# Fetching the own rows of sorted records during the node network, and adding the relation layer's result to them on chip

## The diff under test

- The node network writes its result into `agg0` (whose rows it has already read) instead of a tensor of its own, and SyncE counts groups whose stores have landed in `stored`.
- The records sorted by node are scattered first, straight from the table of records with indices made beforehand, then read back to chip whole (`Sorted.take`). A record now also has its own node.
- Still within the node network, GpSimd fetches the own row of all 10000 records into `x_own` (80 fetches), 4 fetches at a time once the last node group that they need is stored, and puts the records sorted by destination between them.
- The relation layer takes all indices and weights from chip, has 4 instead of 2 buffers for peer rows, and no loops. VectorE adds the product from PSUM to `x_own` (ScalarE's copy of it is gone), and GpSimd puts these rows without adding.

```diff
@@ Records
-    def put_by_dst(self, pool, q):
-        b = q.slot(2)
-        pool.wait_ge(self.d_put[b], q.round(2) * (16 * GP))
-        pool.tensor_copy(self.d_out[:, b, :, :], self.rec[:, bass.ds(q.g * GP, GP), 0:RD])
...
+    def put_by_node(self, pool):
+        for t in range(self.NT):
+            for s in range(2):
+                col = RD + s * RC
+                pool.indirect_dma_start(self.rec_c[:, :], IOA(self.rank[:, t, 1 + s:2 + s], 0),
+                                        self.rec[:, t, col:col + RC], None, bounds_check=self.rec_c.shape[0] - 1,
+                                        oob_is_err=False).then_inc(self.c_put, 16)
+        pool.wait_ge(self.c_put, 32 * self.NT)
+
+    def put_by_dst(self, pool, tiles):
+        for t in tiles:
+            pool.indirect_dma_start(self.rec_d[:, :], IOA(self.rank[:, t, 0:1], 0), self.rec[:, t, 0:RD], None,
+                                    bounds_check=self.rec_d.shape[0] - 1, oob_is_err=False).then_inc(self.d_put, 16)
...
+class Sorted:
...
+    def take(self, pool, rec_c, rows, most):
+        part = self.NT // 4
+        for k in range(4):
+            pool.dma_start(self.rec[:, k * part:(k + 1) * part, :], rows_of(rec_c, k, part, TE)) \
+                .then_inc(self.rec_in, 16)
+        pool.wait_ge(self.rec_in, 64)
+        pool.tensor_copy(self.own[:, :], self.rec[:, :, C_OWN])
+        pool.tensor_copy(self.peer[:, :], self.rec[:, :, C_PEER])
+        pool.tensor_copy(self.put[:, :], self.rec[:, :, C_PUT])
+        pool.tensor_scalar(self.need[:, :], self.rec[:, :, C_OWN], 1.0 / rows, 1.0, ALU.mult, ALU.add) \
+            .then_inc(self.split, 1)
...
@@ node_network, sync
-                sp.dma_start(in_dram(x1_dram, t), on_chip(x1, b, t)).then_inc(x1_out[b], 16)
+                sp.dma_start(in_dram(agg0, t), on_chip(x1, b, t)).then_inc(x1_out[b], 16)
                 if t.ahead(XB).exists():
                     load(t.ahead(XB))
                 sp.dma_start(in_dram(out, t), on_chip(x1, b, t)).then_inc(x1_out[b], 16)
+                if isinstance(t.g, int) and t.g == 0:
+                    return
+                before = t.ahead(-1)
+                sp.wait_ge(x1_out[before.slot(2)], before.round(2) * 32 + 32)
+                sp.sem_inc(stored, 1)
...
             for b in range(2):
                 sp.wait_ge(x1_out[b], 32 * (NG // 2 + 1))
+            sp.sem_inc(stored, 1)
@@ node_network, gpsimd
             pool.wait_ge(R.placed, 1)
-            over_groups(pool, R.NP, 2, 1, lambda q: R.put_by_dst(pool, q))
-            over_groups(pool, R.NT, 2, 0, lambda t: R.put_by_node(pool, t))
+            R.put_by_node(pool)
+            C.take(pool, rec_c, ROWS, NG)
+            per = R.NT * G // C.NT
+            for q in range(C.NT // G):
+                up_to = pool.value_load(C.need[TE - 1:TE, q * G + G - 1:q * G + G], min_val=1, max_val=NG)
+                pool.wait_ge(stored, up_to)
+                pool.sem_inc(taken, 1)
+                for j in range(G):
+                    i = q * G + j
+                    pool.indirect_dma_start(C.x_own[:, i, :], None, agg0[:, :], IOA(C.own[:, i:i + 1], 0),
+                                            bounds_check=N - 1, oob_is_err=False).then_inc(C.own_in, 16)
+                R.put_by_dst(pool, range(q * per, (q + 1) * per))
             R.end_by_dst(pool)
-            R.end_by_node(pool)
+            pool.wait_ge(C.own_in, 16 * C.NT)
@@ relation_layer, gpsimd
-            def body(t):
-                pool.wait_ge(rows_ready, t.g * 2 + 4)
...
-                    pool.indirect_dma_start(out[:, :], IOA(put_idx[:, t.slot(4), j:j + 1], 0),
-                                            rows[:, t.slot(2), j, :], None, bounds_check=N - 1, oob_is_err=False,
-                                            compute_op=ALU.add).then_inc(put[t.slot(4)], 16)
-                if t.ahead(4).exists():
-                    fetch(t.ahead(4))
+            def store(t):
+                pool.wait_ge(rows_ready, t.g * 2 + 2)
...
+                    pool.indirect_dma_start(out[:, :], IOA(C.put[:, i:i + 1], 0), C.x_own[:, i, :], None,
+                                            bounds_check=N - 1, oob_is_err=False).then_inc(put, 16)
+            for t in steps[0:RB]:
+                fetch(t)
+            for t in steps:
+                if t.ahead(RB).exists():
+                    fetch(t.ahead(RB))
+                store(t)
@@ relation_layer, vector: one group
+            def add_own(t):
+                for c in range(2):
+                    i = t.g * G + 2 * c
+                    dve.wait_ge(o_mm, t.g * 2 + c + 1)
+                    dve.tensor_tensor(C.x_own[:, i:i + 2, :], C.x_own[:, i:i + 2, :], p_o[c][:, :, :], ALU.add) \
+                       .then_inc(rows_ready, 1)
...
                 if t.ahead(2).exists():
                     statistics(t.ahead(2))
+                add_own(t)
+                if t.ahead(2).exists():
                     weigh(t.ahead(2))
@@ relation_layer, scalar: one group
-                for c in range(2):
-                    act.wait_ge(o_mm, t.g * 2 + c + 1)
-                    act.copy(rows[:, b, 2 * c:2 * c + 2, :], p_o[c][:, :, :]).then_inc(rows_ready, 1)
```

More of the change, by code:

```diff
@@ L32 @@
 RC = 8
-C_PEER, C_PUT, C_W, C_SAME = 0, 1, 2, 3
+C_PEER, C_PUT, C_W, C_SAME, C_OWN = 0, 1, 2, 3, 4
 class Step:
@@ L204, in __init__ @@
         self.pick = sb("pick", [TE, 2, NT])
[L205 to L208, removed]
+        self.rank = sb("rank", [TE, NT, 3], I32)
         self.small_in = sem("small_in")
@@ L216, in __init__ @@
         self.placed = sem("placed")
[L217 to L220, removed]
+        self.d_put = sem("d_put")
+        self.c_put = sem("c_put")
         self.passed = sem("passed")
@@ L242, in clear @@
     def clear(self, pool):
-        for b in range(2):
-            open_slot(pool, self.K, self.d_put[b], 16 * GP)
         pool.memset(self.rec[:, :, :], 0.0).then_inc(self.rec_cleared, 1)
@@ L336, in places @@
         dve.tensor_copy(rc(CS + C_PEER), node[:, 0, :])
+        dve.tensor_copy(rc(CD + C_OWN), node[:, 0, :])
+        dve.tensor_copy(rc(CS + C_OWN), node[:, 1, :])
         dve.tensor_copy(rc(CD + C_W), pick[:, 0, :])
-        dve.tensor_copy(rc(CS + C_W), pick[:, 0, :]).then_inc(self.placed, 1)
-    def put_by_dst(self, pool, q):
-        b = q.slot(2)
-        pool.wait_ge(self.d_put[b], q.round(2) * (16 * GP))
-        pool.tensor_copy(self.d_out[:, b, :, :], self.rec[:, bass.ds(q.g * GP, GP), 0:RD])
[L345 to L352, removed]
@@ L354, in end_by_dst @@
-    def end_by_dst(self, pool):
[L355 to L376, removed]
@@ L378, in end_by_node @@
-    def end_by_node(self, pool):
-        for b in range(2):
-            pool.wait_ge(self.c_put[b], 32 * (1 + self.NT // 2))
+        dve.tensor_copy(rc(CS + C_W), pick[:, 0, :])
+        dve.tensor_copy(self.rank[:, :, :], self.rec[:, :, RANK_D:RANK_D + 3]).then_inc(self.placed, 1)
+    def put_by_node(self, pool):
[6 more added lines that the diff above has]
+        pool.wait_ge(self.c_put, 32 * self.NT)
@@ new lines, in put_by_dst, with __init__, sb @@
+    def put_by_dst(self, pool, tiles):
+        for t in tiles:
+            pool.indirect_dma_start(self.rec_d[:, :], IOA(self.rank[:, t, 0:1], 0), self.rec[:, t, 0:RD], None,
+                                    bounds_check=self.rec_d.shape[0] - 1, oob_is_err=False).then_inc(self.d_put, 16)
+    def end_by_dst(self, pool):
+        pool.wait_ge(self.d_put, 16 * self.NT)
+class Sorted:
+    def __init__(self, nc, ctx, rows):
+        def sb(name, shape, dt):
+            return ctx.enter_context(nc.sbuf_tensor(f"so_{name}", shape, dt, side="right"))
+        self.NT = rows // TE
+        self.rec = sb("rec", [TE, self.NT, RC], F32)
+        self.own = sb("own", [TE, self.NT], I32)
+        self.peer = sb("peer", [TE, self.NT], I32)
+        self.put = sb("put", [TE, self.NT], I32)
+        self.need = sb("need", [TE, self.NT], I32)
+        self.x_own = sb("x_own", [TE, self.NT, D], F32)
+        self.rec_in = nc.alloc_semaphore("so_rec_in")
+        self.split = nc.alloc_semaphore("so_split")
+        self.own_in = nc.alloc_semaphore("so_own_in")
+    def take(self, pool, rec_c, rows, most):
[9 more added lines that the diff above has]
+            .then_inc(self.split, 1)
+        pool.wait_ge(self.split, 1)
+        pool.tensor_scalar(self.need[:, :], self.need[:, :], float(most), None, ALU.min).then_inc(self.split, 1)
+        pool.wait_ge(self.split, 2)
@@ L946, in broadcast_row, with node_network @@
     return vector.rearrange("(a d) -> a d", a=1).to_broadcast([rows, vector.shape[0]])
-def node_network(nc, K, A, F, R, agg0, x1_dram, out):
+def node_network(nc, K, A, F, R, C, agg0, rec_c, out):
     N = A["x"].shape[0]
@@ L978, in node_network @@
         x1_out = [sem(f"x1_out{b}") for b in range(2)]
+        stored = sem("stored")
+        taken = sem("taken")
         x_shifted = sem("x_shifted")
@@ L1029, in body @@
```

(193 more changed lines are left out.)

## The program it belongs to

```python
edge_index = jnp.stack([src, dst])
h = jnp.maximum(_layernorm(x, axis=-1), 0.0)
x = x + _L0_gnn_ref(h, edge_attr_256, src, dst, We1, be1, We2, be2, Wn1, bn1, Wn2, bn2, eps)
h = jnp.maximum(_layernorm(x, axis=-1), 0.0)
x = x + _L1_gnn_ref(h, edge_index, edge_type_11, weight, bias, alpha)
...
def _L0_gnn_ref(...):
    e = _mlp2(edge_feat, We1, be1, We2, be2)
    msg = jax.nn.relu(node_feat[src] + e)
    out_h = jax.ops.segment_sum(msg, dst, num_segments=N_NODES)
    return _mlp2((1.0 + eps[0]) * node_feat + out_h, Wn1, bn1, Wn2, bn2)

def _L1_gnn_ref(x, edge_index, rel, weight, bias, alpha):
    w = alpha[rel, 0]
    support = x @ weight
    row, col = (edge_index[0], edge_index[1])
    out = jax.ops.segment_sum(w[:, None] * support[col], row, num_segments=x.shape[0])
    out = out + jax.ops.segment_sum(w[:, None] * support[row], col, num_segments=x.shape[0])
    return out + bias
```

## Where the time went without the edit

| | |
|---|---|
| median of 3 runs | 1865.31 us (1859.78 to 1866.08) |
| profiled execution | 1864.58 us, its span 1862.5 us |
| busy in the span | PE 1321.1, DVE 904.1, ACT 531.4, POOL 1042.3 us |
| last store of the node network's output issued | 940.82 us from the span's start |
| first peer row fetch of the relation layer | 950.64 us |
| first instruction of the stage after it | 1279.24 us |

### One profiled run, no edit

The page is one execution under the profiler, slowest core; times in us unless marked ns, Lnnn a source line. Parts: engine busy times, 40 slices in busy tenths (PEclk is TensorE's granted clock), DMA queues, the critical chain, the costliest instruction groups (busy, mean ns, idle before and its releaser), DMA issues. The chain is left out here.

```text
span 1862.5 us, 18970 instructions
## 1 busy us (share of the span) xinstructions
PE 1321.1 (71%) x5158; PEld 956.1 (51%) x5158; DVE 904.1 (49%) x2546; ACT 531.4 (29%) x1095; POOL 1042.3 (56%) x794
## 2 busy tenths in 40 slices
PE   6939970799989999999936555560798936426652
PEld 4626650466656666666625444440565625425542
DVE  5717760344454444444335444442566677524663
ACT  2413330233323333333212222220444410026300
POOL 6026554787247655500047888887665208866287
PEclk9979995899989999999967777775677765557665
DMA  8963322345434444444133444433222003432044
GB/s 268 262 173 68 66 43 24 119 142 150 145 112 140 137 142 150 143 153 139 69 78 57 60 60 61 60 54 61 59 53 58 23 0 37 46 60 69 8 47 46
DMA packets 176611, 169.63 MB, mean 91 GB/s; under 512 B 111365, under 2 KB 137268, under 8 KB 176564
## 3 DMA queue, kind: packets, MB, share of 16 engines
q0 software_dynamic: 120960, 54.07, 19.0%
q1 hardware_dynamic: 47553, 107.89, 18.7%
q10 hardware_dynamic: 8051, 7.14, 1.3%
HBM read 84.12 MB, written 88.01 MB: 92 GB/s over the span
## 5 line engine op out<-in xcount | busy, mean ns | idle before, releaser
L1182 PE MATMUL nn_p_o<-nn_w,nn_hid 128*128 128x256 f32 x1248 | 281.8, 384 | 9.6 <-ACT nn_hid L1115 9.6
L1164 PE MATMUL nn_p_h<-nn_h_t,nn_w 128*128 128x512 f32 (+1 forms) x640 | 278.4, 588 | 0.9 <-DVE nn_h_t L1076 0.9
L1182 PEld LDWEIGHTS nn_p_o<-nn_w,nn_hid 128*128 128x128 f32 x1248 | 235.5, 191 | 48.6 <-issue 16.8
L2043 POOL DMA_INDIRECT out_x<-a_rows,a_idx x80 | 174.6, 2182 | 77.2 <-issue 76.0
L1164 PEld LDWEIGHTS nn_p_h<-nn_h_t,nn_w 128*128 128x128 f32 x640 | 121.3, 191 | 135.3 <-issue 133.3
L1283 POOL DMA_INDIRECT out_x<-rl_rows,rl_put_idx x80 | 159.8, 1998 | 29.1 <-issue 27.4
L621 POOL DMA_INDIRECT agg<-em_rows,em_put_idx x40 | 80.0, 2000 | 167.2 <-issue 157.0
L1536 POOL DMA_INDIRECT as_x<-out_x,as_idx x80 | 112.4, 1405 | 65.0 <-issue 34.7
L119 POOL DMA_DIRECT2D token<-ident x20 | 11.1, 560 | 214.5 <-POOLq L85 142.7
L374 POOL DMA_INDIRECT rec_by_node<-rc_c_out,rc_c_idx x80 | 95.6, 1195 | 56.1 <-POOL rc_c_idx L368 38.7
L1091 DVE TENSOR_TENSOR nn_x<-nn_x,nn_p_o 128x512 f32<-128x512 f32 x80 | 54.9, 688 | 145.8 <-PE nn_p_o L1182 141.6
(11 more groups left out here) (253 smaller groups left out, 2568.7 us busy)
## 6 DMA issues: line engine op xcount, KB each, us to landing
agg<-nn_x SPq DMA_DIRECT2D x5, 4000.0 KB, 47.1
nn_x<-in_x SPq DMA_DIRECT2D x39, 512.0 KB, 5.2
nn_agg<-agg SPq DMA_DIRECT2D x39, 512.0 KB, 6.8
x_by_node<-nn_x SPq DMA_DIRECT2D x39, 512.0 KB, 3.0
out_x<-nn_x SPq DMA_DIRECT2D x39, 512.0 KB, 7.3
em_ef_t<-in_edge_attr_t ACTq DMA_DIRECT2D x10, 500.0 KB, 7.6
rc_got<-node_table,rc_idx POOLq DMA_INDIRECT x80, 3.5
rec_by_node<-rc_c_out,rc_c_idx POOLq DMA_INDIRECT x80, 4.2
```

What stands on the lines that cost most here:

```text
L1164: mm = pe.matmul(p_h[k][:, 0:n], w1[:, c, k * P:(k + 1) * P], h_t[:, b, c, 0:n], start=(c == 0), stop=(c == DC - 1))
L1182: mm = pe.matmul(p_o[c][:, jj, :], hid[:, b, k, j * P:(j + 1) * P], w2[:, k, :], start=(k == 0), stop=(k == HC - 1))
L2043: pool.indirect_dma_start(out[:, :], IOA(idx[:, b, j:j + 1], 0), rows[:, b, j, :], None, bounds_check=N - 1, oob_is_err=False, compute_op= ...
```

## Expected

The prediction took GpSimd to bound the relation layer: 1865 - 64 (plain puts) - 6 (earlier fetch) + 5 (last groups) + 12 (handover) is 1812 us, 1800 without tail losses; it took 1807, 8 times in 10 between 1788 and 1828.

## Timing with the edit

The kernel now needs 2.8% less time.

| | before | after |
|---|---|---|
| median of 4 runs each | 1865.69 us (1859.78 to 1868.94) | 1810.7 us (1808.27 to 1816.34) |
| ratio, 95% interval | | 0.9718 [0.9685, 0.9751] |
| span of the profiled execution | 1862.5 us | 1814.6 us |
| last output store of the node network issued, to first peer fetch | 9.8 us | 18.1 us |
| first peer fetch, to first instruction of the next stage | 328.6 us | 269.7 us |

The ratio compares the fast runs of the two kernels and is not exactly the quotient of the two medians, which would be 0.9705.

The account below looks back on a forecast made before the run.

Parts of the forecast that it names:

- GpSimd bounds the relation layer: Relation layer: GpSimd's fetches, adding puts and gaps fill 327 of 329 us; it stays the bound after the change.
- VectorE's chain: Relation layer: VectorE's work through a group takes 10.5 to 11.5 us, just under GpSimd's about 12.4.
- A plain put costs 1.20 us: Relation layer: each of 80 puts takes 1.20 us instead of 2.00 without adding, 64 us saved.
- The first fetch comes 6 us earlier: Start of the relation layer: indices already on chip bring the first peer fetch about 6 us earlier than 950.64.
- The end of the own fetches: Handover after the node network's last stores: four fetches, two puts and a landing stay unhidden, 12 us added.
- The other own fetches are hidden under TensorE: Node network: nearly all 128 us of own fetches hidden, TensorE being busy 590 of 621 us.
- The last groups may give back 5 us: End of the relation layer: the last groups, no longer covered by fetches, may lose 5 us.
- The way to a slower kernel: Relation layer: plain 1 KB puts also take 2.0 us, handover and disturbance remain, 1875 us; slower given 0.04.

## Review

### Why the prediction was right, and which of its terms were off

The change makes the kernel 2.8% faster (medians 1865.69 and 1810.7 us, ratio 0.9718), and the forecast of 1807 us in a range of 1788 to 1828 holds it. The main cause of the gain is that the relation layer's 80 puts write plainly instead of adding. A put occupied GpSimd for 2.00 us and now does for 1.34, which is 52.3 us less on the engine that fills this stage. Two runs show it. The changed kernel with only the adding put restored took 1870.41 us, no faster than before (ratio 1.0026). The old kernel with only its puts made plain took 1817.34 us, a ratio of 0.9764 where the whole change has 0.9718.

Point by point:

- **GpSimd bounds the relation layer, before and after.** Right, with one figure misread: the 327 us of fetches, puts and gaps are not all between the first fetch and the next stage. 4.3 us of them lie ahead of the first fetch, and the last put ended 5.8 us before the next stage, so that GpSimd filled 322.7 of 328.6 us. In the changed kernel it fills 263.9 of 269.7, with the same 5.8 at the end. VectorE's chain was put at 10.5 to 11.5 us a group; where its groups' rows were already on chip, early in the stage, its subtractions follow each other every 9.7 to 10.2 us (986.71, 996.89, 1006.71, 1016.40 and 1026.25 us), and later, when GpSimd sets the pace, every 13.1.
- **A plain put costs 1.20 us, as the scatter of 32-byte records does, so that 64 us go.** The mechanism was right, and the size of this term was off: 52.3 us. Undisturbed puts do take 1.19 to 1.26 us, but in 15 of the 20 groups one starts inside VectorE's subtraction of the bias row and takes 1.7 to 2.06. With that subtraction reading only one tensor (a column of the bias in place of the row, in four short instructions), all 80 puts took 1.213 us in the mean, and the stage was 10.1 us shorter. The price was taken from an instruction that ran beside other VectorE work, and applied where such a subtraction falls once into each group.
- **The first fetch comes 6 us earlier, with the indices on chip.** Right: with the last 8 own fetches left out, the first peer fetch came 3.5 us after the last store's issue, against 9.8 before, 6.3 us less. In the kernel before, the records were loaded from 944.00 us on and VectorE made the first indices from them at 949.39, and the fetch followed at 950.64.
- **The end of the own fetches costs 12 us.** It costs 14.6 us: 18.1 us from the last store to the first peer fetch, 3.5 without the last two blocks. The step assumed that only the last block of four fetches and two puts remains to be done once everything is stored. But the block ahead of it starts only at 937.33 us, 1.5 us after SyncE issued the stores of the last full group at 935.81: SyncE counts a group as stored only after it has issued the stores of the next. So both blocks, 9.4 us each, came one behind the other, and the last started at 946.73 us only. The last store had landed at 945.32, so by this trace 1.4 of the 2.6 us that the term was short come from the late count; no run with an earlier count was made.
- **The other own fetches are hidden under TensorE.** Right: TensorE is busy 590.36 us in the node network, as it was (590.30), and the last store is issued 1.4 us later. So small a difference says nothing by itself: the old kernel and the old one with plain puts have the same node network, and this moment differs by 9.5 us between them (940.82 and 931.33).
- **The last groups may give back 5 us.** Smaller: all waits for others in the gaps of the puts are 2.6 us (26.5 less 23.9 of issue), where they were 1.7.
- **The way to a slower kernel** was a put of a 1 KB row that takes 2.0 us without adding, too. It does not: 1.20 us undisturbed, in the changed kernel and in the old one with plain puts.

With the measured terms the sum is -52.3 - 6.3 + 14.6 = -44 us, where the forecast had -58; the two profiled spans are 47.9 us apart and the two medians 55, so the median lies closer to the forecast than its terms do, and that closeness is in part luck. The spans' other 4 us are 6.6 us in the relation layer beyond the puts, above all shorter gaps between GpSimd's instructions, which the forecast did not have, less 1.4 us lost before the handover and 1.3 behind the stage. Outside the plain puts, the change's parts nearly cancel: the relation layer gets 7 us from them with adding puts and 11 with plain ones, and the handover takes 8.

### What to carry to other kernels

When GpSimd's issue of indirect DMAs fills a stage, count its time per instruction by kind: an adding put costs 2.00 us here and a plain one 1.20, so it pays to fetch the rows to be added to under another engine's stage and to add on VectorE. Look at what is in flight on VectorE beside them: an elementwise operation with both inputs in SBUF lengthened the one GpSimd DMA that started inside it, and writing it as four short ones with one tensor input was worth 10 us in 20 groups. One input is no guarantee: a long bf16 operation with one input lengthened a fetch from 1.31 to 2.81 us. Work that is hidden under a stage but depends on its last results comes out at its end, and a counter that is raised one group late can make that end longer, here by 1.4 us as the trace has it.

### What the runs showed of the hardware

- An indirect DMA of GpSimd is lengthened when it starts inside a VectorE operation with both tensor inputs in SBUF: a plain put then ends 1.06 to 1.10 us after that operation (1104.35 against 1103.28 us), a fetch 1.15 to 1.17 us after it, so that the earlier it starts inside, the longer it takes. One that is already under way is not: the adding puts of the old kernel began 0.17 to 0.48 us ahead of the same subtraction in 16 of 20 groups and kept to their 1.99 to 2.01 us, while one that began 0.82 us into it took 2.27 and a fetch that began 0.33 us into it 2.04. So the old kernel hid nearly all of this cost by its timing, and the changed one pays it. VectorE's subtraction itself took 1.19 to 1.23 us in the changed kernel and no longer than 1.26 in the old one. The Trainium skill's page "SBUF — State Buffer", section "Who interferes with whom", has the rule that a VectorE instruction with two SBUF inputs contends with a GpSimd instruction that reads SBUF; by that rule, the traces agree, 1.2 against 2.02 us. The same section infers in a remark that descriptor generation is left alone by such an operation, and for these indirect DMAs the measurement decides otherwise.
- VectorE's addition with one input in PSUM and the scan, which reads PSUM too, did not lengthen the fetches that started inside them (1.29 and 1.27 us in the mean of 16 and 15).
- A VectorE operation with one tensor input did: 5000 bf16 values in each of 8 partitions, 2.76 us. A fetch that started inside it took 2.81 us and ended 1.18 us after it; one that started 0.27 us behind it took 1.31.
- The adding put's 2.00 us is the same for rows from `rl_rows` and from `x_own` (1998 and 1995 ns), and for plain puts the length of the row plays no part that shows: 1.20 us for 32 bytes and for 1 KB.
